# A recurrent step on four engines: 1-z on ScalarE, its product with n on GpSimd

## The chip, the cores and the metric

The kernel runs on one Trainium2 chip, on 8 cores, each with a part of the batch of its own and no traffic between them. A core has five engines that matter here: TensorE (PE in the profile), VectorE (DVE), ScalarE (ACT), GpSimd (POOL) and the queue that starts transfers (SP). Each runs its instructions in order and waits for the others by semaphores. The metric is the device time of the slowest core in microseconds; lower is better.

## The reference

The input is 128 graphs of 128 nodes with 128 features, and their adjacency matrices. Four residual blocks follow one another: a gated graph network of three recurrent steps, two graph attentions, and a transformer layer. The change is in the first block:

```python
def _gru_cell(inp, h, w_ih, w_hh, b_ih, b_hh):
    gi = inp @ w_ih.T + b_ih
    gh = h @ w_hh.T + b_hh
    i_r, i_z, i_n = jnp.split(gi, 3, axis=-1)
    h_r, h_z, h_n = jnp.split(gh, 3, axis=-1)
    r = jax.nn.sigmoid(i_r + h_r)
    z = jax.nn.sigmoid(i_z + h_z)
    n = jnp.tanh(i_n + r * h_n)
    return (1.0 - z) * n + z * h
...
for i in range(L):                                  # L = 3
    m = jnp.einsum('bnd,de->bne', h, weight[i])
    aggr = jnp.einsum('bst,bsd->btd', A, m)         # A: adjacency != 0
    h = _gru_cell(aggr, h, w_ih, w_hh, b_ih, b_hh)
```

## The kernel before

Each core has 16 graphs, in four sets of four. A set is a tile of 128 partitions and 512 columns (4 graphs x 128), features on the partitions, nodes along the columns. Two sets at a time are worked on as two streams, s = 0 and 1, for three steps k each; then come the next two sets (turn t). That makes twelve recurrent steps, in the order `ORDER` (line 316): turn, then step, then stream. Each engine has a program of its own that walks through this list, and the order on an engine is as it is written there. A step of one stream thus overlaps with the beginning of the next step of the other.

In a step TensorE (lines 370 to 410) turns the state so that nodes are on the partitions, sums it over the neighbours, and multiplies state and sum by the gate weights; for precision each operand is a high and a low half in 16 bits, so a gate takes three products for either operand. The pre-activations stay in PSUM, scaled by 64: r in bank C or D, z in E or F, the hidden part of n in G or H, the summed part in A or B.

ScalarE (lines 442 to 465) does, for step c: the high half of the aggregate (`agg`, line 448), r (452), z (455), then the two copies of the turned nodes of the *following* step (`take_nodes`, 439), then n as a tanh of `arg` (462). The next thing in its queue is the aggregate of the following step. `take_first` (434) brings in the first state of a set.

VectorE (lines 523 to 561) does: `rn`, the product of r and the hidden part (527); `arg`, plus the summed part (531); then other work that depends on the step: statistics of a set to come (`statistics`, 121, at (k, s) = (0, 1) and (1, 1)), their combination (`aggregate`, 127 and 131, at (1, 0) and (2, 0)), a normalisation of four pieces (`normalise`, 156, tile `norm_z`, at (1, 1) and (2, 1)), an adjacency made to 16 bits (474, in the third steps of the first turn), a result added to x (495), and weights in the first three steps (`wt.other_weights`, `wt.score_weights`, `wt.hidden_weights`). Then `kept`, the product of 1-z and n (552); `agg_low`, the low half of the following step's aggregate (489); `state`, the sum of `kept` and `zh` (557); and the high and low half of the new state (482, 484).

GpSimd (lines 571 to 579) waits for z and makes `zh`, z times the old state (574), and `keep`, 1-z (575). After it, at (1, 0) and (2, 0), it takes an inverse root (145, a power) for a normalisation to come, and in the last four steps it makes a mask (933) from the adjacency, used in the next block. GpSimd has no access to PSUM in this kernel; all its operands are in SBUF.

The waits around the product in the kernel before:

```python
dve.wait_ge(n_ready, c + 1)
dve.wait_ge(keep_ready, c + 1)
nc.vector.tensor_tensor(kept[s][:], keep[s][:], n[s][:], ALU.mult).then_inc(kept_done, 1)
if then:
    agg_low(*then)
dve.wait_ge(zh_ready, c + 1)
dve.wait_ge(kept_done, c + 1)
nc.vector.tensor_tensor(state[s][:], kept[s][:], zh[s][:], ALU.add).then_inc(state_ready, 1)
```

After the twelfth step the state is turned back and added to x, and the attention block, which needs it, begins.

Of the kernel before, what the change touches and what calls it, by code (L numbers as in the profile page):

```python
# [9 lines left out]
P = 128  # L10
# [16 lines left out]
GATE_SCALE = 64.0  # L27
# [144 lines left out]
def weights(nc, mk, io, w, banks):  # L172
# [3 lines left out]
    gp = unpack(gru_pack[:], GRU_PACK)  # L176
# [75 lines left out]

    def gate_biases(dve):
        nc.vector.tensor_tensor(w["b_rz"][:], gp["b_ih"][:, 0:2], gp["b_hh"][:, 0:2], ALU.add)
        nc.vector.tensor_copy(w["b_in"][:], gp["b_ih"][:, 2:3])
        nc.vector.tensor_scalar(w["b_hn"][:], gp["b_hh"][:, 2:3], GATE_SCALE, None, ALU.mult)

# [35 lines left out]
def gated_graph(nc, mk, io, w, x_sb, adj, norm, wt, banks):  # L293
# [135 lines left out]
    def scalar(act):  # L429
        def take_first(m):  # L430
            act.wait_ge(norm.z_turned, GRU + m + 1)
            if m >= STREAMS:
                act.wait_ge(zh_ready, number(m // 2 - 1, 0, m % 2) + 1)
            nc.scalar.activation(first[m % 2][:], r_b[m % 2][:], ACT.Relu).then_inc(first_ready, 1)

        def take_nodes(t, k, s):
            for part in range(2):
                act.wait_ge(nodes_mm, number(t, k, s) * 2 + part + 1)
                inst = nc.scalar.activation(nodes[s][:, part, :], turn_b[s][part], ACT.Copy)
            inst.then_inc(nodes_ready, 1)  # L440

        def run(take_next):
            take_first(0)
            take_nodes(0, 0, 0)
            for t, k, s in ORDER:
                c, then = number(t, k, s), following(t, k, s)
                act.wait_ge(agg_mm, c + 1)
                nc.scalar.activation(agg[s][:, 0, :], agg_b[s][:], ACT.Copy).then_inc(agg_hi_ready, 1)
                if (k, s) == (0, 0):
                    take_first(t * STREAMS + 1)  # L450
                act.wait_ge(r_mm, c + 1)
                nc.scalar.activation(r[s][:], r_b[s][:], ACT.Sigmoid, bias=w["b_rz"][:, 0:1],  # L452
                                     scale=1 / GATE_SCALE).then_inc(r_ready, 1)
                act.wait_ge(z_mm, c + 1)
                nc.scalar.activation(z[s][:], z_b[s][:], ACT.Sigmoid, bias=w["b_rz"][:, 1:2],  # L455
                                     scale=1 / GATE_SCALE).then_inc(z_ready, 1)
                if then:
                    take_nodes(*then)
                else:
                    take_next()  # L460
                act.wait_ge(arg_ready, c + 1)
                nc.scalar.activation(n[s][:], arg[s][:], ACT.Tanh, bias=w["b_in"][:],  # L462
                                     scale=1 / GATE_SCALE).then_inc(n_ready, 1)
                if (k, s) == (STEPS - 1, 0) and t < TURNS - 1:
                    take_first((t + 1) * STREAMS)

        parts = Parts()
        parts.run = run
        return parts

    def vector(dve):
# [35 lines left out]
        def run():  # L507
            wt.marks(dve)
            moments(nc, dve, norm, GRU, x_of(GRU))
            wt.gate_weights(dve)  # L510
            normalise(nc, dve, norm, GRU, columns_of(x_sb, 0))
            moments(nc, dve, norm, GRU + 1, x_of(GRU + 1))
            halve(0, 0, 0)
            wt.gate_biases(dve)
            adjacency(0)
            wt.folded_gates(dve, 0)
            normalise(nc, dve, norm, GRU + 1, columns_of(x_sb, 1))
            agg_low(0, 0, 0)
            for l in range(1, STEPS):
                wt.folded_gates(dve, l)  # L520
            adjacency(1)
            halve(0, 0, 1)
            for t, k, s in ORDER:
                c, then = number(t, k, s), following(t, k, s)
                ahead = GRU + (t + 1) * STREAMS
                dve.wait_ge(r_ready, c + 1)
                nc.vector.scalar_tensor_tensor(out=rn[s][:], in0=hn_b[s][:], scalar=w["b_hn"][:], in1=r[s][:],  # L527
                                               op0=ALU.add, op1=ALU.mult).then_inc(rn_done, 1)
                dve.wait_ge(in_mm, c + 1)
                dve.wait_ge(rn_done, c + 1)  # L530
                nc.vector.tensor_tensor(arg[s][:], agg_b[s][:], rn[s][:], ALU.add).then_inc(arg_ready, 1)  # L531
                if k == 0 and s == 0 and t > 0:
                    result(t * STREAMS - 1)
                if k == STEPS - 1 and s == 1 and t < TURNS - 1:
                    result(t * STREAMS)
                if (k, s) in ((0, 1), (1, 1)):
                    statistics(nc, norm, ahead + k, x_of(ahead + k))
                if (k, s) in ((1, 0), (2, 0)):
                    aggregate(nc, dve, norm, ahead + k - 1)
                if (k, s) in ((1, 1), (2, 1)):  # L540
                    normalise(nc, dve, norm, ahead + k - 1, columns_of(x_sb, (ahead + k - 1) % SETS))
                if (t, k, s) == (0, 0, 0):
                    wt.other_weights(dve)
                if (t, k, s) == (0, 0, 1):
                    wt.score_weights(dve, r_b[0])
                if (t, k, s) == (0, 1, 0):
                    wt.hidden_weights(dve)
                if k == STEPS - 1 and t < TURNS - 1:
                    adjacency((t + 1) * STREAMS + s)
                dve.wait_ge(n_ready, c + 1)  # L550
                dve.wait_ge(keep_ready, c + 1)
                nc.vector.tensor_tensor(kept[s][:], keep[s][:], n[s][:], ALU.mult).then_inc(kept_done, 1)  # L552
                if then:
                    agg_low(*then)
                dve.wait_ge(zh_ready, c + 1)
                dve.wait_ge(kept_done, c + 1)
                nc.vector.tensor_tensor(state[s][:], kept[s][:], zh[s][:], ALU.add).then_inc(state_ready, 1)  # L557
                if k < STEPS - 1:
                    halve(t, k + 1, s)
                elif t < TURNS - 1:  # L560
                    halve(t + 1, 0, s)
# [5 lines left out]
    def gpsimd(pool):  # L567
        def run(mask):
            for s in range(STREAMS):
                inverse_root(nc, pool, norm, w, GRU + s)  # L570
            for t, k, s in ORDER:
                c = number(t, k, s)
                pool.wait_ge(z_ready, c + 1)
                nc.gpsimd.tensor_tensor(zh[s][:], z[s][:], h_of(k, s)[:], ALU.mult).then_inc(zh_ready, 1)  # L574
                nc.gpsimd.tensor_scalar(keep[s][:], z[s][:], -1.0, 1.0, ALU.mult, ALU.add).then_inc(keep_ready, 1)
                if (k, s) in ((1, 0), (2, 0)):
                    inverse_root(nc, pool, norm, w, GRU + (t + 1) * STREAMS + k - 1)
                if c >= len(ORDER) - SETS:
# [1103 lines left out]
def program(nc, io, out):  # L1682
    sems = []
    with ExitStack() as kept:
# [3 lines left out]
        def maker(stack, name):  # L1688
# [2 lines left out]
        banks = {b: kept.enter_context(nc.psum_tensor(f"bank{b}", [P, 512], F32)) for b in "ABCDEFGH"}  # L1691
        x_sb = sb("x_sb", [P, GRAPHS, P])
        w = {k: sb(k, s, F32) for k, s in dict(
            b_rz=[P, 2], b_in=[P, 1], b_hn=[P, 1], W1a2_all=[P, P], W2a1_all=[P, P], W2a2_all=[P, P],
            pack=[P, sum(PACK.values())], row_pack=[P, sum(ROW_PACK.values())],
            ident=[P, P], minus_half=[P, G], bv_all=[P, P], bo_all=[P, P]).items()}
        w.update(unpack(w["pack"][:], PACK))
# [260 lines left out]
```

## Time and profile before

| | us |
|---|---|
| median of 3 runs (245.78, 246.18, 248.93) | 246.18 |
| the profiled execution | 245.68 |
| its span on the slowest core (core 1; all cores 240.2 to 243.8) | 243.8 |
| of it the recurrent steps, from the first `rn` to the end of the last `state` | 21.7 to 91.5 |
| busy over the span: TensorE / VectorE / ScalarE / GpSimd | 206.2 / 194.2 / 146.7 / 75.0 |

The profile is of one execution, on its slowest core; times in it are counted from the start of the span. The chain of waits follows back from the last instruction to what released each one; its shares over the span are TensorE 43%, VectorE 31%, ScalarE 8%, GpSimd 2%, and 9% that the profile puts to nothing. An instruction's duration reaches from its start to its end, and the next one on the same engine may start some tens of ns before that end; the distance from start to start is called its slot here. A bracket behind a row tells how long its engine was idle just before and what released it.

### The profile page before, as it was taken

To read this page: it belongs to the slowest core of one execution; us is meant where nothing else is said; L and a number is where in the kernel's file an instruction comes from. 1 tells how busy PE (TensorE), PEld (TensorE's weight loads), DVE (VectorE), ACT (ScalarE), POOL (GpSimd) and SP (SyncE) were. 2 spreads that over 40 slices of the span, in tenths; PEclk is the share of its full clock that TensorE was granted. 3 is DMA by queue.
4 is the path that set the end of the run, shared out by engine and by line. 5 is a ranking of instruction groups with operands and counts; after the bars stand their busy time and mean duration, and the time that the engine had idled before them with its cause. 6 is when DMAs were issued, how large, how long until landed. Compare 5 with 4: busy or idle time off the path is not lost.

```text
span 243.8 us, 5949 instructions; the slowest of 8 cores (240.2 to 243.8 us)
## 1 busy us (share of the span) xinstructions
PE 206.2 (85%) x2300; PEld 134.2 (55%) x2300; DVE 194.2 (80%) x576; ACT 146.7 (60%) x311; POOL 75.0 (31%) x79
## 2 busy tenths in 40 slices
PE   5777998888999868768778999967989999989980
PEld 1344543445444436556667565744656767867770
DVE  2688999999899986688899998876667689779563
ACT  3028555666655574589787876578446566447630
POOL 3113343433359581111112120079900020131221
PEclk9779999999999997999999999999999999999997
DMA  6991000000000000000000013220000000000111
GB/s 127 259 226 68 3 0 0 3 0 1 3 1 0 0 0 0 3 0 3 3 1 0 0 47 86 67 65 8 3 5 3 3 5 3 0 0 0 46 64 65
DMA packets 4251, 7.13 MB, mean 29 GB/s; under 512 B 640, under 2 KB 2432, under 8 KB 4096
## 3 DMA queue, kind: packets, MB, share of 16 engines
q1 hardware_dynamic: 4224, 6.76, 10.1%
q8 instruction: 18, 0.29, 0.5%
q14 instruction: 9, 0.07, 0.1%
HBM read 4.14 MB, written 1.05 MB: 21 GB/s over the span
## 4 chain that ended last, share of the span: by engine, by line
PE 43%; DVE 31%; issue 9%; ACT 8%; DMA 4%; POOL 2%; DVEq 1%; SPq 0%; POOLq 0%
DMA x_sb<-in_x 4%; DVE norm_z L156 4%; PE bankG L1497 3%; DVE gru_rn L527 3%; DVE gru_split L484 3%; DVE gru_state L557 3%; PE bankF L1273 3%; ACT att_probs L756 2%; DVE gru_kept L552 2%; DVE norm_stats L121 2%; DVE gru_split L482 2%; PE bankH L1284 2%; DVE attn_top L1316 2%; DVE gru_arg L531 2%; PE bankA L1171 1%
## 5 line engine op out<-in xcount | busy, mean ns | idle before, releaser
L145 POOL TENSOR_TENSOR norm_rstd<-norm_vareps,minus_half 128x4 f32<-128x4 f32 x16 | 16.8, 1053 | 54.0 <-DVE norm_vareps L131 54.0
L121 DVE BATCH_NORM_STATS2 norm_stats<-x_sb 128x6 f32<-128x128 f32 x64 | 13.9, 279 | 4.8 <-DMA x_sb<-in_x 4.6
L574 POOL TENSOR_TENSOR gru_zh<-gru_z,gru_state 128x512 f32<-128x512 f32 x8 | 10.2, 1270 | 21.0 <-ACT gru_z L455 21.0
L156 DVE TENSOR_SCALAR norm_z<-x_sb,norm_mv,norm_rstd 128x128 f32<-128x128 f32 x48 | 14.4, 364 | 0.4 <-POOL norm_rstd L145 0.3
L145 POOL TENSOR_TENSOR ffn_norm_rstd<-ffn_norm_vareps,minus_half 128x4 f32<-128x4 f32 x4 | 4.1, 1025 | 30.7 <-DVE ffn_norm_vareps L131 30.7
L1421 POOL TENSOR_TENSOR ffn_rstd<-ffn_vareps,minus_half 128x4 f32<-128x4 f32 (+1 forms) x5 | 5.2, 1031 | 23.2 <-DVE ffn_vareps L1606 23.2
L574 POOL TENSOR_TENSOR gru_zh<-gru_z,gru_first 128x512 f32<-128x512 f32 x4 | 5.1, 1268 | 21.3 <-ACT gru_z L455 21.3
L462 ACT ACTIVATE gru_n<-gru_arg,b_in 128x512 f32<-128x512 f32 x12 | 8.7, 724 | 3.1 <-DVE gru_arg L531 2.9
L452 ACT ACTIVATE gru_r<-bankD,b_rz 128x512 f32<-128x512 f32 x6 | 4.1, 689 | 10.4 <-PE bankD L366 10.4
L1273 PE MATMUL bankF<-attn_probs,v 128*17 128x128 f32 x256 | 10.1, 276 | 0.0
L980 POOL TENSOR_SCALAR h<-h 128x512 f32<-128x512 f32 x4 | 6.0, 1490 | 13.0 <-DVE attn_shift L1332 13.0
L452 ACT ACTIVATE gru_r<-bankC,b_rz 128x512 f32<-128x512 f32 x6 | 4.1, 690 | 9.4 <-PE bankC L366 9.4
L1497 PEld LDWEIGHTS bankG<-pack,ffn_hidden 128*128 128x128 f32 x80 | 9.6, 191 | 0.3
L1497 PE MATMUL bankG<-pack,ffn_hidden 128*128 128x128 f32 x80 | 9.7, 276 | 0.0
L1178 PE MATMUL bankC<-q,k 32*128 32x256 f16 x66 | 9.3, 268 | 0.5 <-issue 0.5
L1297 ACT ACTIVATE attn_probs<-bankE 128x512 f32<-128x512 f32 x10 | 6.0, 596 | 5.8 <-PE bankC L1178 5.7
L1297 ACT ACTIVATE attn_probs<-bankD 128x512 f32<-128x512 f32 x11 | 6.6, 597 | 4.8 <-PE bankE L1178 4.8
L1178 PE MATMUL bankD<-q,k 32*128 32x256 f16 x66 | 9.3, 268 | 0.0
L552 DVE TENSOR_TENSOR gru_kept<-gru_keep,gru_n 128x512 f32<-128x512 f32 x12 | 8.3, 688 | 1.1 <-ACT gru_n L462 0.7
L1316 DVE TENSOR_REDUCE attn_top<-bankB 128x4 f32<-128x512 f32 x10 | 6.8, 684 | 2.8 <-PE bankG L1171 2.8
L1297 ACT ACTIVATE attn_probs<-bankC 128x512 f32<-128x512 f32 x11 | 6.6, 597 | 4.0 <-PE bankD L1178 3.9
L1171 PE MATMUL bankA<-k,q 32*128 32x128 f16 x120 | 8.5, 215 | 0.2 <-issue 0.2
(390 smaller groups left out, 781.9 us busy)
## 6 DMA issues: line engine op xcount, KB each, us to landing
pack<-in_pack SPq DMA_DIRECT2D x1, 1030.5 KB, 10.6
x_sb<-in_x SPq DMA_DIRECT2D x4, 256.0 KB, 10.4
adj<-in_adj SPq DMA_DIRECT2D x4, 256.0 KB, 10.4
attn_turned<-barred SPq DMA_DIRECT2D x8, 96.0 KB, 2.1
out<-ffn_xo SPq DMA_DIRECT2D x3, 256.0 KB, 2.2
wt_gru_pack<-in_gru_pack SPq DMA_DIRECT2D x1, 579.0 KB, 6.1
attn_turned<-barred SPq DMA_DIRECT2D x8, 64.0 KB, 2.4
row_pack<-in_row_pack SPq DMA_DIRECT2D x1, 384.0 KB, 12.2
```

What stands on the lines that cost most here:

```text
L121: nc.vector.bn_stats(norm.stats[i % 2][:, g, :], x[:, graph(g)])
L145: nc.gpsimd.tensor_tensor(norm.rstd[s][:], norm.vareps[s][:], w["minus_half"][:], ALU.pow).then_inc(norm.rstd_ready, 1)
L156: inst = nc.vector.tensor_scalar(z[:, graph(g)], x[:, graph(g)], norm.mv[s][:, g, 0:1], norm.rstd[s][:, g:g + 1], ALU.subtract, ALU.mult)
L462: nc.scalar.activation(n[s][:], arg[s][:], ACT.Tanh, bias=w["b_in"][:], scale=1 / GATE_SCALE).then_inc(n_ready, 1)
L552: nc.vector.tensor_tensor(kept[s][:], keep[s][:], n[s][:], ALU.mult).then_inc(kept_done, 1)
L574: nc.gpsimd.tensor_tensor(zh[s][:], z[s][:], h_of(k, s)[:], ALU.mult).then_inc(zh_ready, 1)
L1171: return nc.tensor.matmul(bank[:, out], q[m][rows, a, 2 * half + g, par], k[m][rows, b, graph(2 * half + g)], start=False, stop=last)
L1178: return nc.tensor.matmul(out.rearrange("p (r n) -> p r n", r=2), k[m][rows, b, graph(2 * half + g)], q[m][rows, a, 2 * half + g], start=F ...
L1273: inst = nc.tensor.matmul(o_b[32 * j:32 * j + HD + 1, graph(pair)], v[:, m * G + 2 * half + g, 2 * pair + par, :], probs[n % RING][:, grap ...
L1297: nc.scalar.activation(probs[n % RING][:], s2_b[n % RING][:], ACT.Exp).then_inc(probs_ready, 1)
L1316: nc.vector.reduce_max(top[m][:, pair, 4 * half:4 * half + 4], by_graph(query_bank(n)[:]), AX.X).then_inc(top_ready, 1)
L1497: inst = nc.tensor.matmul(out_bank(f, g)[:, graph(g)], hidden[s][:, b, graph(g)], w["Wff2_T"][:, b, :], start=first and b == 0 and g == gr ...
```

## The change

`keep`, 1-z, is no longer made from z by GpSimd (`z * -1 + 1`) but by ScalarE, as the sigmoid of the negated argument, straight from the PSUM bank of z, between the copies of the following step's nodes and n. It needs the negated sum of the two biases, made once by VectorE at the start. The product `kept` moves from VectorE to GpSimd, with its two waits; there it stands behind `zh` and ahead of the inverse root and the mask. VectorE's waits for n and for `keep` go with it; its wait for `kept_done` ahead of `state` stays.

```diff
--- before.py
+++ after.py
@@ -252,6 +252,8 @@
 
     def gate_biases(dve):
         nc.vector.tensor_tensor(w["b_rz"][:], gp["b_ih"][:, 0:2], gp["b_hh"][:, 0:2], ALU.add)
+        nc.vector.scalar_tensor_tensor(out=w["b_keep"][:], in0=gp["b_ih"][:, 1:2], scalar=-1.0, in1=gp["b_hh"][:, 1:2],
+                                       op0=ALU.mult, op1=ALU.subtract)
         nc.vector.tensor_copy(w["b_in"][:], gp["b_ih"][:, 2:3])
         nc.vector.tensor_scalar(w["b_hn"][:], gp["b_hh"][:, 2:3], GATE_SCALE, None, ALU.mult)
 
@@ -458,6 +460,8 @@
                     take_nodes(*then)
                 else:
                     take_next()
+                nc.scalar.activation(keep[s][:], z_b[s][:], ACT.Sigmoid, bias=w["b_keep"][:],
+                                     scale=-1 / GATE_SCALE).then_inc(keep_ready, 1)
                 act.wait_ge(arg_ready, c + 1)
                 nc.scalar.activation(n[s][:], arg[s][:], ACT.Tanh, bias=w["b_in"][:],
                                      scale=1 / GATE_SCALE).then_inc(n_ready, 1)
@@ -547,9 +551,6 @@
                     wt.hidden_weights(dve)
                 if k == STEPS - 1 and t < TURNS - 1:
                     adjacency((t + 1) * STREAMS + s)
-                dve.wait_ge(n_ready, c + 1)
-                dve.wait_ge(keep_ready, c + 1)
-                nc.vector.tensor_tensor(kept[s][:], keep[s][:], n[s][:], ALU.mult).then_inc(kept_done, 1)
                 if then:
                     agg_low(*then)
                 dve.wait_ge(zh_ready, c + 1)
@@ -572,7 +573,9 @@
                 c = number(t, k, s)
                 pool.wait_ge(z_ready, c + 1)
                 nc.gpsimd.tensor_tensor(zh[s][:], z[s][:], h_of(k, s)[:], ALU.mult).then_inc(zh_ready, 1)
-                nc.gpsimd.tensor_scalar(keep[s][:], z[s][:], -1.0, 1.0, ALU.mult, ALU.add).then_inc(keep_ready, 1)
+                pool.wait_ge(keep_ready, c + 1)
+                pool.wait_ge(n_ready, c + 1)
+                nc.gpsimd.tensor_tensor(kept[s][:], keep[s][:], n[s][:], ALU.mult).then_inc(kept_done, 1)
                 if (k, s) in ((1, 0), (2, 0)):
                     inverse_root(nc, pool, norm, w, GRU + (t + 1) * STREAMS + k - 1)
                 if c >= len(ORDER) - SETS:
@@ -1691,7 +1694,7 @@
         banks = {b: kept.enter_context(nc.psum_tensor(f"bank{b}", [P, 512], F32)) for b in "ABCDEFGH"}
         x_sb = sb("x_sb", [P, GRAPHS, P])
         w = {k: sb(k, s, F32) for k, s in dict(
-            b_rz=[P, 2], b_in=[P, 1], b_hn=[P, 1], W1a2_all=[P, P], W2a1_all=[P, P], W2a2_all=[P, P],
+            b_rz=[P, 2], b_in=[P, 1], b_keep=[P, 1], b_hn=[P, 1], W1a2_all=[P, P], W2a1_all=[P, P], W2a2_all=[P, P],
             pack=[P, sum(PACK.values())], row_pack=[P, sum(ROW_PACK.values())],
             ident=[P, P], minus_half=[P, G], bv_all=[P, P], bo_all=[P, P]).items()}
         w.update(unpack(w["pack"][:], PACK))
```

## Rows read from the trace of the kernel before

**Rows 1.** windows: length, busy us (count) of PE, PEld, DVE, ACT, POOL, clock

```profile
21.66:91.47 69.81, 60.88 (x406) 32.11 (x404) 65.15 (x145) 43.71 (x75) 34.63 (x32) 1.00 0.00 1
```

**Rows 2.** groups by line, 10 to 100 us: busy us, mean ns

```profile
L574 POOL TENSOR_TENSOR gru_zh<-gru_z,gru_state 128x512 f32<-128x512 f32 x8 | 10.2, 1270 | 21.0 <-ACT gru_z L455 21.0
...
L145 POOL TENSOR_TENSOR norm_rstd<-norm_vareps,minus_half 128x4 f32<-128x4 f32 x6 | 6.7, 1122 | 9.2 <-DVE norm_vareps L131 9.2
...
L452 ACT ACT_TABLE_LOAD x1 | 1.3, 1283 | 0.0
...
L256 DVE TENSOR_SCALAR b_hn<-wt_gru_pack 128x1 f32<-128x1 f32 x1 | 0.1, 144 | 0.0
```

**Rows 3.** timeline, ScalarE and VectorE, step 7: start us, duration us

```profile
59.11 0.59 ACT L439 ACTIVATE gru_nodes<-bankF 128x512 f16<-128x512 f16 x1
...
59.59 0.72 ACT L462 ACTIVATE gru_n<-gru_arg,b_in 128x512 f32<-128x512 f32 x1
...
60.40 0.69 DVE L552 TENSOR_TENSOR gru_kept<-gru_keep,gru_n 128x512 f32<-128x512 f32 x1 [0.44 <-ACT gru_n L462]
...
61.95 0.68 DVE L557 TENSOR_TENSOR gru_state<-gru_kept,gru_zh 128x512 f32<-128x512 f32 x1
```

**Rows 4.** timeline, ScalarE and VectorE, step 4

```profile
38.96 0.68 ACT L455 ACTIVATE gru_z<-bankF,b_rz 128x512 f32<-128x512 f32 x1
...
40.16 0.60 ACT L439 ACTIVATE gru_nodes<-bankE 128x512 f16<-128x512 f16 x1
...
40.43 0.69 DVE L531 TENSOR_TENSOR gru_arg<-bankB,gru_rn 128x512 f32<-128x512 f32 x1
...
41.16 0.72 ACT L462 ACTIVATE gru_n<-gru_arg,b_in 128x512 f32<-128x512 f32 x1 [0.40 <-DVE gru_arg L531]
...
41.82 1.10 DVE L156 TENSOR_SCALAR norm_z<-x_sb,norm_mv,norm_rstd 128x128 f32<-128x128 f32 x4
...
42.83 0.68 DVE L552 TENSOR_TENSOR gru_kept<-gru_keep,gru_n 128x512 f32<-128x512 f32 x1
...
44.04 0.68 DVE L557 TENSOR_TENSOR gru_state<-gru_kept,gru_zh 128x512 f32<-128x512 f32 x1
```

**Rows 5.** timeline, GpSimd and VectorE, steps 11, 12; first `norm_z` also alone

```profile
84.75 1.93 POOL L933 TENSOR_SCALAR links<-adj 128x512 bf16<-128x512 int32 x1
...
87.39 1.27 POOL L574 TENSOR_TENSOR gru_zh<-gru_z,gru_state 128x512 f32<-128x512 f32 x1 [0.72 <-ACT gru_z L455]
...
88.23 1.93 DVE L156 TENSOR_SCALAR norm_z<-x_sb,norm_mv,norm_rstd 128x128 f32<-128x128 f32 x4
...
88.23 0.52 DVE L156 TENSOR_SCALAR norm_z<-x_sb,norm_mv,norm_rstd 128x128 f32<-128x128 f32 x1
...
90.86 0.69 DVE L557 TENSOR_TENSOR gru_state<-gru_kept,gru_zh 128x512 f32<-128x512 f32 x1
```

**Rows 6.** timeline, all three engines, step 3

```profile
34.04 0.61 ACT L439 ACTIVATE gru_nodes<-bankF 128x512 f16<-128x512 f16 x1
...
34.99 0.62 POOL L575 TENSOR_SCALAR gru_keep<-gru_z 128x512 f32<-128x512 f32 x1
...
35.17 0.46 DVE L131 TENSOR_SCALAR norm_vareps<-norm_mv 128x4 f32<-128x4 f32 x1
...
35.99 0.69 DVE L246 SCALAR_TENSOR_TENSOR Wff<-pack,Wff 128x512 f16<-128x512 f32 x1
...
37.80 0.68 DVE L557 TENSOR_TENSOR gru_state<-gru_kept,gru_zh 128x512 f32<-128x512 f32 x1
```

**Rows 7.** timeline, VectorE and GpSimd, step 9

```profile
71.72 0.69 DVE L552 TENSOR_TENSOR gru_kept<-gru_keep,gru_n 128x512 f32<-128x512 f32 x1
...
71.79 1.49 POOL L145 TENSOR_TENSOR norm_rstd<-norm_vareps,minus_half 128x4 f32<-128x4 f32 x1 [0.17 <-DVE norm_vareps L131]
```

**Rows 8.** timeline, ScalarE and VectorE, step 2

```profile
27.98 0.61 ACT L439 ACTIVATE gru_nodes<-bankE 128x512 f16<-128x512 f16 x1
...
31.52 0.68 DVE L557 TENSOR_TENSOR gru_state<-gru_kept,gru_zh 128x512 f32<-128x512 f32 x1
```

## The prediction

> **What bounds the kernel now.** I number the recurrent steps 1 to 12 in the order in which they run. I read the chain of waits first: between 20 and 91 us it goes mostly through VectorE. The table by stretch agrees: VectorE is busy 65.15 of 69.81 us, TensorE 60.88, ScalarE 43.71, GpSimd 34.63 [rows 1]. VectorE works in order, so in a step a microsecond taken off its queue counts only if what it waits for next is there as much earlier. Then I read the instructions in order of time around the end of a step: after `arg` VectorE does other work (statistics, a normalisation, an adjacency), then `kept`, then `agg_low` of the next step, then `state`. Each of the last three holds a slot of 0.6 us: in step 4 the two slots from `kept` to `state` are 42.83 to 44.04 [rows 4].
>
> **The change, part by part.** Taken off VectorE: 12 slots of 0.6 us, 7.3 us in all, if nothing is late. Added to ScalarE: 12 sigmoids from PSUM; the nearest row is `z` itself, 0.68 us [rows 4], of which 0.11 overlap with the next instruction (the copy at 59.11 lasts 0.59, n starts 0.48 after it) [rows 3]: slots of 0.57, 6.8 us. On GpSimd 12 instructions of 0.62 us [rows 6] leave and 12 products come; the product of the same shape there, `zh`, takes 1.27 us in every row [rows 2]. GpSimd gains 12 x 0.65 = 7.8 us on 34.63, far from full. The bias at the start is one more 128x1 instruction; its neighbour takes 0.14 us [rows 2], at most 0.1 us on the path.
>
> The new path is n, then 1.27 us on GpSimd, then `state`. First, n itself. ScalarE now runs the new sigmoid between the second copy of the nodes and n. The second copy holds 0.48 us (59.11 to 59.59) [rows 3], the sigmoid 0.57, so n starts no sooner than 1.05 us after the second copy. It also starts no sooner than 0.73 us after `arg` (40.43 to 41.16, after 0.40 us of idling) [rows 4]; that idling covers most of the sigmoid where `arg` is late. Then 0.72 us for n and 0.09 us until a waiting engine starts (59.59 + 0.72 = 60.31, `kept` starts at 60.40) [rows 3], 1.27 for the product, 0.10 to VectorE: **`state` starts 2.18 us after n starts**, or when VectorE has done `agg_low`, if that is later. Behind n in ScalarE's queue stands the copy of the next aggregate, which `agg_low` waits for; its delay stays under that of `state`. The rest of the kernel follows the last `state`, so I add up the shifts of `state`.
>
> *Short steps (1, 7, 8, 9; other work up to 0.9 us).* Step 7: the second copy starts at 59.11, n at 60.16, `state` at 62.34 instead of 61.95 [rows 3]: 0.39 us later. Before, VectorE hid the wait under its own product; now it idles for GpSimd's. The other three give 0.35 each: **+1.44**.
>
> *Steps with long other work and no shared port (2, 5, 11).* Step 2: copy 27.98, n 29.03, `state` 31.21 instead of 31.52 [rows 8]: -0.31. Step 5 +0.05, since its n and next aggregate move by 0.05. Step 11 about 0: VectorE waits for r after it anyway. **-0.26**.
>
> *Step 3.* n at 35.09, `state` at 37.27 instead of 37.80 [rows 6]: -0.53, if GpSimd starts its product at 35.90 unhindered. But there VectorE runs a two-input instruction from SBUF, of 0.69 us. Two rows bear on that. A GpSimd power that began 0.07 us after such an instruction took 1.49 us, where the mean of its kind is 1.12 in the same stretch [rows 2, 7]. And a VectorE instruction on 128x4 elements, begun while GpSimd's 0.62 us instruction ran, took 0.46 us and ended 0.02 us after it [rows 6]. The two engines hinder each other. With the product put behind it, `state` is at 37.72: **-0.08**; the bound on the other side is -0.53.
>
> *Steps with a normalisation (4, 6, 10, 12).* Step 4: GpSimd wants to start at 41.21 + 0.81 = 42.02, amid the four `norm_z` (41.82 to 42.83, slots of 0.25). Without hindrance `state` would come 0.61 earlier, at 43.43. But in step 12 the same four take 1.93 us instead of 1.10 while GpSimd runs [rows 4, 5]: the first alone takes 0.52 us, and GpSimd's next instructions slip in between the others. With its own 0.35 us (1.10 less three slots) taken off, it was let in at 88.40, about 0.25 before the end of `zh` at 88.66. I put the product of step 4 after the first `norm_z`, at 42.08; the other three run from 43.10 to 43.85, `agg_low` to 44.45, `state` 0.41 later than now. Had the product to wait for all four, it would be 0.16 later, so the order matters little. Worked the same way, the others give +0.44, +0.10 (there GpSimd already delays the four now) and, for step 12, +0.41: the mask of 1.93 us [rows 5] now comes after the product and pushes `zh` by 0.9. Four steps: **+1.36**; free of hindrance they would give -1.2, as step 6 can gain nothing (r is bound by TensorE there).
>
> What a page says is a sentence beside this. The Trainium skill (SBUF — State Buffer, "Who interferes with whom") has VectorE and GpSimd share one pair of ports, locked for a whole instruction of either, the second fully blocked; the rows agree in kind, but show the release 0.25 us early. By the strict rule VectorE would lose 0.25 us more in each of the four steps, and the sum would be 1 us higher.
>
> **Sum:** 1.44 - 0.26 - 0.08 + 1.36 + 0.07 (bias) = +2.5 us. The profiled execution took 245.7 us, 0.5 below the median of the runs shown, 246.2; with +2.5 these give 248.2 and 248.7. I forecast **248.4 us**, 1% slower, within the 2% (4.9 us) that I take as the least that can be told from no change.
>
> **Rivals.**
> (a) *No hindrance between GpSimd and VectorE.* Then 1.44 - 0.31 + 0.05 - 0.53 - 1.2 + 0.07 = -0.5 us, 245.5: not slower. For it: `zh` is 1.27 us in all rows [rows 2] beside VectorE's work on PSUM; against it: [rows 5 to 7]. It decides if `norm_z` of step 4 still takes 1.10 us with the product beside it, at once.
> (b) *Slower by over 2%: the lock holds all VectorE work, `agg_low` and the statistics included.* Then `agg_low` can't lie under the product: in seven steps it starts when the product lets go, 0.81 + 1.27 - 0.25 = 1.83 us after n, and `state` 0.61 later: 0.26 more than above, 1.8 us in all; in step 2 the rest of the other work also waits, 0.7 us more. That is +5.0 us, 250.7 to 251.2 by the two starting points. Against it: `zh` runs beside `arg`, which has one operand in PSUM, without either growing. It passes 2% once `agg_low` starts only after the product in most steps.
> (c) *GpSimd's queue becomes late in steps 9 to 12*, where product, power, mask and `zh` stand in one line: 1.27 + 1.12 + 1.93 + 1.27 = 5.6 us of a step of some 5.5. With the power stretched to 1.49 as in [rows 7], 0.4 above its mean, and the mask as much, `state` of steps 10 and 12 would slip another 0.8 us each: 2.5 + 1.6 = +4.1, 249.8 to 250.3. Against it: GpSimd sits idle for 0.72 us ahead of the last `zh` now [rows 5], and the masks are not needed until the next block.
> (d) *The table of ScalarE is loaded anew for the added sigmoid.* 1.28 us each would ruin it, but one load stands before the first r and none between sigmoid and tanh [rows 2]; nothing is added.
> (e) *All slots are won:* -7.3 us, 239. It needs the product to lie under `agg_low` alone, 0.6 us against 2.18; excluded but for a far faster product.
>
> **How the numbers follow.** Forecast (+1.2 to +3.5) 0.55; (a), with half measures, 0.24; (c) 0.09; (b) 0.09, nearly all over 2%; (d) and (e) and the unforeseen 0.03, split. The range reaches from 245.2, where (a) lies on the profiled execution, to 250.5, where (c) ends; it leaves out (b) and (e). Faster by over 2%: 0.02; within: 0.87; slower: 0.11.
>
> **What would show it.** In the changed profile: n starts 1.05 us after the second copy in steps 7 and 8; `state` waits for GpSimd's product in the short steps, with VectorE idle 0.3 to 0.8 us ahead of it; `agg_low` follows the other work at once; `norm_z` of steps 4 and 12 grows by about a microsecond, or the product does. I am wrong if `norm_z` keeps 1.10 us with a product of 1.27 beside it (then a), if `agg_low` grows (then b), or if the product takes much other than 1.27 us.

## The result and the profile after

The changed kernel is slower by 1.6%: the ratio of its time to that of the kernel before is 1.0158, 95% interval 1.0115 to 1.0202. The median of its five runs is 250.9 us (249.4 to 251.2); the ratio leaves out disturbed runs of either kernel, and 1.0158 of 246.18 is 250.1. So it moved the way that was forecast, by 3.9 us instead of 2.5; 250.1 is inside the range given (245.2 to 250.5; the median of the runs lies just above it), but 3.9 is above what the forecast's own mechanism was to cost at most (3.5). The profiled execution took 250.9 us, its span on the slowest core (core 3) 249.1.

The first lines of the page of the changed kernel: busy us by engine, the granted clock of TensorE in 40 slices, the shares of the chain, and the two groups that are new or wait newly.

```profile
PE 209.7 (84%) x2300; PEld 136.5 (55%) x2300; DVE 189.5 (76%) x565; ACT 152.7 (61%) x323; POOL 82.8 (33%) x79
...
PEclk9999999999999996579999999999999999999996
...
PE 48%; DVE 21%; ACT 16%; issue 6%; POOL 3%; DMA 3%; DVEq 0%; POOLq 0%; SPq 0%
...
L578 POOL TENSOR_TENSOR gru_kept<-gru_keep,gru_n 128x512 f32<-128x512 f32 x12 | 15.7, 1306 | 12.0 <-ACT gru_n L466 12.0
...
L558 DVE TENSOR_TENSOR gru_state<-gru_kept,gru_zh 128x512 f32<-128x512 f32 x12 | 8.2, 687 | 2.5 <-POOL gru_kept L578 2.4
```

VectorE is busy 4.7 us less than the 194.2 before (12 products less, but longer normalisations), ScalarE 6.0 more, GpSimd 7.8 more. VectorE's share of the chain fell from 31% to 21%; GpSimd's product is in it now, with 3%. The product's mean is 1306 ns, and `state` waits 2.4 us for it in total. And the clock has a dent, 6, 5 and 7 tenths in three slices from 93 to 112 us, behind the recurrent steps.

The time divides well at two marks that all cores show: the start of the first `rn` and the start of the last `state`. The first stretch, before the marks, is loading; the second is the twelve steps, and it is the same on all cores to 0.04 us (but for core 1 of the kernel before, 69.20); the third is the rest of the kernel. Medians over the eight cores, worked out from VectorE's rows of each core:

| us | to the first `rn` | the steps | the rest | the rest, longest core |
|---|---|---|---|---|
| before | 20.76 | 68.94 | 152.25 | 153.05 |
| changed | 20.93 | 71.34 | 153.24 | 156.16 |

**The steps cost +2.40 us** (forecast: +2.46, and 0.07 for the bias ahead of them; the 0.17 that the first stretch is longer can't be told from nothing, as that stretch took 20.4 to 21.2 us in the other runs too). The rest costs another 1.0 us on the median core and some 3 us on the slowest one, which is the one that counts; the forecast had nothing there.

How the 2.40 us come about, step by step: the shift of the start of `state`, counted from the first `rn`, changed kernel less kernel before, as growth from one step to the next, from the medians over the cores.

| step | 1 | 2 | 3 | 4 | 5 | 6 | 7 | 8 | 9 | 10 | 11 | 12 |
|---|---|---|---|---|---|---|---|---|---|---|---|---|
| forecast | .35 | -.31 | -.08 | .41 | .05 | .44 | .39 | .35 | .35 | .10 | 0 | .41 |
| measured | .33 | -.40 | .06 | .44 | .05 | .13 | .34 | .02 | .34 | .44 | .33 | .33 |

(Step 11 has +0.33 at its `state`, but the `rn` after it waits for r, as forecast, and starts with hardly more shift than the one before; step 12 then adds 0.65 from there.)

Step 7 of the changed kernel in order of time, ScalarE, GpSimd and VectorE (start us, duration us); it answers to [rows 3]:

```profile
59.61 0.59 ACT L441 ACTIVATE gru_nodes<-bankF 128x512 f16<-128x512 f16 x1
...
60.09 0.69 ACT L463 ACTIVATE gru_keep<-bankE,b_keep 128x512 f32<-128x512 f32 x1
...
60.66 0.73 ACT L466 ACTIVATE gru_n<-gru_arg,b_in 128x512 f32<-128x512 f32 x1
...
61.53 1.26 POOL L578 TENSOR_TENSOR gru_kept<-gru_keep,gru_n 128x512 f32<-128x512 f32 x1 [1.32 <-ACT gru_n L466]
...
61.91 0.69 DVE L493 TENSOR_TENSOR gru_agg<-bankB,gru_agg 128x512 f16<-128x512 f32 x1 [1.45 <-ACT gru_agg L450]
...
62.90 0.69 DVE L558 TENSOR_TENSOR gru_state<-gru_kept,gru_zh 128x512 f32<-128x512 f32 x1 [0.30 <-POOL gru_kept L578]
```

The second copy, 0.48 us later the new sigmoid, 0.57 later n: 1.05 us, as worked out. The product waits for n, takes 1.26 us, and VectorE, done with `agg_low`, stands idle for 0.30 us until it is there. From n to `state` it is 2.24 us, 2.18 were forecast. Most of VectorE's idling lies one instruction earlier: `agg_low` waits 1.45 us for ScalarE's copy of the aggregate, which stands behind the new sigmoid and n.

Step 4, which answers to [rows 4], and step 6:

```profile
41.82 2.12 DVE L156 TENSOR_SCALAR norm_z<-x_sb,norm_mv,norm_rstd 128x128 f32<-128x128 f32 x4
...
42.09 1.26 POOL L578 TENSOR_TENSOR gru_kept<-gru_keep,gru_n 128x512 f32<-128x512 f32 x1 [1.29 <-ACT gru_n L466]
...
43.87 0.68 DVE L493 TENSOR_TENSOR gru_agg<-bankA,gru_agg 128x512 f16<-128x512 f32 x1
...
44.47 0.68 DVE L558 TENSOR_TENSOR gru_state<-gru_kept,gru_zh 128x512 f32<-128x512 f32 x1
...
53.96 1.11 DVE L156 TENSOR_SCALAR norm_z<-x_sb,norm_mv,norm_rstd 128x128 f32<-128x128 f32 x4
...
54.87 1.66 POOL L578 TENSOR_TENSOR gru_kept<-gru_keep,gru_n 128x512 f32<-128x512 f32 x1 [1.32 <-ACT gru_n L466]
...
54.98 0.42 DVE L478 TENSOR_SCALAR gru_A<-adj 128x512 f16<-128x512 int32 x1
...
56.63 0.69 DVE L558 TENSOR_TENSOR gru_state<-gru_kept,gru_zh 128x512 f32<-128x512 f32 x1 [0.52 <-POOL gru_kept L578]
```

In step 4 the product starts at 42.09, after the first of the four `norm_z`, and the second (42.07 to 43.43) stands until it is nearly over: 2.12 us for the four instead of 1.10. Nothing of VectorE's slot is saved. In step 6 n is late, so the product comes when the four are all but done; there it is the product that grows, to 1.66 us, and VectorE's adjacency keeps its 0.42.

Step 12 of the changed kernel, which answers to [rows 5], with TensorE's wait for the last state as its last row:

```profile
89.92 1.26 POOL L575 TENSOR_TENSOR gru_zh<-gru_z,gru_state 128x512 f32<-128x512 f32 x1
...
89.96 3.36 DVE L156 TENSOR_SCALAR norm_z<-x_sb,norm_mv,norm_rstd 128x128 f32<-128x128 f32 x4
...
91.15 1.26 POOL L578 TENSOR_TENSOR gru_kept<-gru_keep,gru_n 128x512 f32<-128x512 f32 x1
...
93.25 0.68 DVE L558 TENSOR_TENSOR gru_state<-gru_kept,gru_zh 128x512 f32<-128x512 f32 x1
...
93.98 0.66 PE L363 MATMUL bankB<-ident,gru_state 128*128 128x128 f32 x4 [2.10 <-DVE gru_state L558]
```

The same wait in the kernel before, by the same view:

```profile
91.61 0.66 PE L361 MATMUL bankB<-ident,gru_state 128*128 128x128 f32 x4 [1.46 <-DVE gru_state L557]
```

`zh`, pushed back by the mask, and the product run one after the other beside the normalisation, which takes 3.36 us instead of 1.93. TensorE's wait for the last state grows from 1.46 to 2.10 us, and behind it its granted clock falls to the lower of its two levels, 1.2 GHz of 2.4 (0.50 from 97 to 107 us on the slowest core), on six of eight cores; in the kernel before it falls on three, for a shorter time.

### The profile page after: what moved, and what is told of

Its sections match the earlier page's. It is cut to its first block, busy times and chain, and to the rows that moved or that the text cites. A ratio compares the mean times of both kernels' runs of the same rounds, so it can differ in the third digit from the quotient of the medians.

```text
span 249.1 us, 5950 instructions; the slowest of 8 cores (241.7 to 249.1 us)
## 1 busy us (share of the span) xinstructions
PE 209.7 (84%) x2300; PEld 136.5 (55%) x2300; DVE 189.5 (76%) x565; ACT 152.7 (61%) x323; POOL 82.8 (33%) x79
## 3 DMA queue, kind: packets, MB, share of 16 engines
HBM read 4.14 MB, written 1.05 MB: 21 GB/s over the span
## 4 chain that ended last, share of the span: by engine, by line
PE 48%; DVE 21%; ACT 16%; issue 6%; POOL 3%; DMA 3%; DVEq 0%; POOLq 0%; SPq 0%
DMA wt_gru_pack<-in_gru_pack 3%; ACT att_probs L759 3%; DVE norm_z L156 3%; PE bankG L1500 3%; POOL gru_kept L578 3%; PE bankF L1276 3%; DVE gru_split L488 2%; DVE gru_state L558 2%; ACT gru_nodes L441 2%; PE bankC L166 2%; PE bankH L1287 2%; ACT att_new L774 2%; DVE attn_top L1319 2%; ACT gru_n L466 2%; PE bankA L1174 1%
## 5 line engine op out<-in xcount | busy, mean ns | idle before, releaser
L145 POOL TENSOR_TENSOR norm_rstd<-norm_vareps,minus_half 128x4 f32<-128x4 f32 x16 | 16.2, 1011 | 56.2 <-DVE norm_vareps L131 56.2
L578 POOL TENSOR_TENSOR gru_kept<-gru_keep,gru_n 128x512 f32<-128x512 f32 x12 | 15.7, 1306 | 12.0 <-ACT gru_n L466 12.0
L156 DVE TENSOR_SCALAR norm_z<-x_sb,norm_mv,norm_rstd 128x128 f32<-128x128 f32 x48 | 17.9, 436 | 0.1
L983 POOL TENSOR_SCALAR h<-h 128x512 f32<-128x512 f32 x4 | 6.0, 1490 | 13.0 <-DVE attn_shift L1335 13.0
L558 DVE TENSOR_TENSOR gru_state<-gru_kept,gru_zh 128x512 f32<-128x512 f32 x12 | 8.2, 687 | 2.5 <-POOL gru_kept L578 2.4
```

Source lines behind the costliest of these rows:

```text
L145: nc.gpsimd.tensor_tensor(norm.rstd[s][:], norm.vareps[s][:], w["minus_half"][:], ALU.pow).then_inc(norm.rstd_ready, 1)
L156: inst = nc.vector.tensor_scalar(z[:, graph(g)], x[:, graph(g)], norm.mv[s][:, g, 0:1], norm.rstd[s][:, g:g + 1], ALU.subtract, ALU.mult)
L578: nc.gpsimd.tensor_tensor(kept[s][:], keep[s][:], n[s][:], ALU.mult).then_inc(kept_done, 1)
```

## The experiments

A summary first; the texts follow. "Clock" counts the cores, of eight, whose mean granted clock was below 1.00 in the 25 us behind the last `state`, and the lowest of them; "wait" is TensorE's wait for the last state, alike on the eight cores to 0.04 us. Medians of the steps are over the eight cores. The last two kernels ran once, with no time of the kernel before that they could be compared with, so only their steps and their wait are used.

| kernel | steps, us | wait, us | clock | ratio to before (95%) |
|---|---|---|---|---|
| before | 68.94 | 1.46 | 3, 0.93 | |
| changed | 71.34 | 2.10 | 6, 0.73 | 1.0158 (1.0115 to 1.0202) |
| keep_only | 68.27 | 1.14 | 1, 0.93 | 0.9996 (0.9961 to 1.0031) |
| product_only | 72.05 | 2.46 | 6, 0.80 | 1.0204 (1.0146 to 1.0262) |
| product_after_norm | 72.66 | 2.77 | 7, 0.80 | 1.0277 (1.0218 to 1.0336) |
| after_filled | 71.35 | 0 | 0 | 1.0103 (1.0044 to 1.0163) |
| before_gap | 70.16 | 2.67 | 8, 0.80 | 1.0122 (1.0070 to 1.0175) |
| before_filled | 68.94 | 0.32 | 0 | 0.9981 (0.9947 to 1.0015) |
| keep_filled | 68.27 | 0 | 0 | 0.9931 (0.9900 to 0.9962) |
| light_product | 71.15 | 2.22 | 6, 0.73 | 1.0141 (1.0050 to 1.0232) |
| light_two | 66.84 | 0.93 | 1, 0.93 | none |
| one_step | 68.08 | 0 | 0 | none |

### The two halves

keep_only, against the changed kernel:

```diff
 # VectorE
+                dve.wait_ge(n_ready, c + 1)
+                dve.wait_ge(keep_ready, c + 1)
+                nc.vector.tensor_tensor(kept[s][:], keep[s][:], n[s][:], ALU.mult).then_inc(kept_done, 1)
                 if then:
 # GpSimd
-                pool.wait_ge(keep_ready, c + 1)
-                pool.wait_ge(n_ready, c + 1)
-                nc.gpsimd.tensor_tensor(kept[s][:], keep[s][:], n[s][:], ALU.mult).then_inc(kept_done, 1)
```

> Half of the change: 1-z by ScalarE as in the changed kernel, the product of 1-z and n back on VectorE, where it was. Theory (the loss sits in the product on GpSimd): the stretch from the first rn to the last state, 68.94 us before and 71.34 changed on the median core, comes back to 68.6 to 69.4. Short steps lose up to 0.57 us where n waits for the new sigmoid (step 7), steps 3, 9 and 12 win some, as GpSimd no longer makes 1-z beside VectorE. norm_z of step 12 falls from 1.93 to under 1.6 us. Rival (the loss is the longer ScalarE queue): the stretch stays at 70.5 or more.

The steps take 68.27 us, 0.67 less than before. Step 7 loses 0.19, steps 3, 10 and 12 win 0.27, 0.41 and 0.38 (step 9, named among the winners, wins nothing); `norm_z` of step 12 takes 1.6 us. So the sigmoid on ScalarE is no loss at all; with GpSimd relieved it is a small gain in the steps, which the ratio of the whole can't show. (The 68.27 lies 0.33 below the favourable end of what was expected.)

product_only, against the kernel before:

```diff
 # VectorE
-                dve.wait_ge(n_ready, c + 1)
-                dve.wait_ge(keep_ready, c + 1)
-                nc.vector.tensor_tensor(kept[s][:], keep[s][:], n[s][:], ALU.mult).then_inc(kept_done, 1)
 # GpSimd, behind zh and 1-z
+                pool.wait_ge(keep_ready, c + 1)
+                pool.wait_ge(n_ready, c + 1)
+                nc.gpsimd.tensor_tensor(kept[s][:], keep[s][:], n[s][:], ALU.mult).then_inc(kept_done, 1)
```

> The other half: 1-z stays on GpSimd, the product goes there too, behind zh and 1-z. Theory (the path n, 1.27 us on GpSimd, state is what costs, and ScalarE's sigmoid adds 0 to 0.57 us to it in a step): the stretch of the steps is between the two, 70.0 to 71.0 us; in the short steps 1, 7, 8 and 9 VectorE still idles ahead of state for the product, norm_z of step 4 still grows to about 2.1 us. Rival (ScalarE's sigmoid alone is the loss): the stretch is at 69 or less.

The steps take 72.05 us. That is a miss, as I had expected them between the two kernels, and they are 0.71 longer than with the whole change; the whole is slower than before by 2.0%. The product alone is the loss, and more than the loss. Step 3 shows why it is more (GpSimd, then VectorE):

```profile
35.17 1.38 POOL L575 TENSOR_TENSOR gru_kept<-gru_keep,gru_n 128x512 f32<-128x512 f32 x1
...
35.46 1.64 DVE L246 SCALAR_TENSOR_TENSOR Wff<-pack,Wff 128x512 f16<-128x512 f32 x1
```

Counted from `rn`, n starts 0.38 us earlier here than in the changed kernel, as no sigmoid stands ahead of it, and the product 0.28 earlier; VectorE comes to its instruction with two operands in SBUF 0.45 us later, one of its small instructions being hindered by 1-z on GpSimd as in [rows 6]. So the product begins *ahead* of that instruction, which takes 1.64 us instead of 0.69. In the changed kernel the order is the other way, and the product pays 0.1 us:

```profile
35.87 0.69 DVE L246 SCALAR_TENSOR_TENSOR Wff<-pack,Wff 128x512 f16<-128x512 f32 x1
...
36.32 1.37 POOL L578 TENSOR_TENSOR gru_kept<-gru_keep,gru_n 128x512 f32<-128x512 f32 x1 [0.96 <-ACT gru_n L466]
```

Step 3 has +0.81 here and +0.06 there. Step 6 has +0.35 instead of +0.13, as the product starts amid the four `norm_z` and not behind them (2.06 us instead of 1.11).

### Does the hindrance go away if the two are kept apart?

```diff
                 pool.wait_ge(n_ready, c + 1)
+                if (k, s) in ((1, 1), (2, 1)):
+                    pool.wait_ge(norm.z_ready, GRU + (t + 1) * STREAMS + k)
```

> The changed kernel; in steps 4, 6, 10 and 12 GpSimd's product also waits until VectorE's four norm_z are done. Theory (the two engines hinder each other on their way to SBUF): norm_z of step 4 falls from 2.12 back to 1.10 us although GpSimd does the same work, the product starts about 0.8 us later, and state of step 4 comes at +0.2 instead of +0.43 us against the kernel before; steps 10 and 12 likewise within 0.3 of the changed kernel; the stretch of the steps is 70.8 to 71.6. Rival (no hindrance, norm_z is long for another reason): norm_z stays above 1.5 us in step 4, and the wait only adds, 72.5 or more.

VectorE, GpSimd, GpSimd, VectorE in steps 4 and 5:

```profile
40.82 1.11 DVE L156 TENSOR_SCALAR norm_z<-x_sb,norm_mv,norm_rstd 128x128 f32<-128x128 f32 x4
...
42.09 1.26 POOL L580 TENSOR_TENSOR gru_kept<-gru_keep,gru_n 128x512 f32<-128x512 f32 x1 [2.30 <-DVE norm_z L156]
...
44.35 1.38 POOL L575 TENSOR_TENSOR gru_zh<-gru_z,gru_state 128x512 f32<-128x512 f32 x1 [0.99 <-ACT gru_z L457]
...
44.65 1.63 DVE L488 TENSOR_TENSOR gru_split<-gru_state,gru_split 128x512 f16<-128x512 f32 x1
```

`norm_z` is back at 1.11 us with the same work on GpSimd: its length came from the overlap. But the time got worse: the stretch of 72.66 us lies where the rival had put it (72.5 or more), not the theory (70.8 to 71.6), though the rival's other sign, a `norm_z` above 1.5 us, did not come. `state` of step 4 is at +0.43, not +0.2, since the product starts 0.16 us after the last `norm_z` and takes all of its 1.26. And `agg_low`, now early, brings r and z of the next step early, so `zh` of step 5 begins just ahead of VectorE's low half (two operands in SBUF), which takes 1.63 us instead of 0.69: +1.02 in step 5. The collision was not removed but moved to the next pair. So `zh` hinders VectorE too when the order is unlucky, as it did beside the normalisation of step 12 in the kernel before [rows 5].

### How much hangs on the length of the product?

light_product, against the changed kernel (light_two has `0.5, 0.0, ALU.mult, ALU.add`):

```diff
-                nc.gpsimd.tensor_tensor(kept[s][:], keep[s][:], n[s][:], ALU.mult).then_inc(kept_done, 1)
+                nc.gpsimd.tensor_scalar(kept[s][:], n[s][:], 0.5, None, ALU.mult).then_inc(kept_done, 1)
```

> The changed kernel with GpSimd's product replaced by n times a constant, one operand instead of two, some 0.62 us instead of 1.27; the factor 1-z is left out of the computation. Theory (state waits for n plus the length of GpSimd's instruction): in the short steps 1, 7 and 9 state comes 0.3 us earlier than in the kernel before instead of 0.34 later, or as soon as agg_low is done; the stretch of the steps falls from 71.34 to 68 to 69.2 us; norm_z of step 4 falls from 2.12 to some 1.4. Rival (the hand-over between engines costs, not the length): the short steps lose more than 0.2 us still, the stretch is at 70.5 or more.

The expectation missed: the instruction with one operand and one operation took 1.50 us, longer than the product. Step 1 shifts by 0.58 instead of 0.34: the 0.24 that the instruction is longer come out one to one.

> As the run with one operand in GpSimd's product, but written as a multiplication and an addition (n times 0.5 plus 0), the form that took 0.62 us as 1-z in the kernel before, where the multiplication alone took 1.50 us; the factor 1-z is left out of the computation. Theory (state follows n by 0.97 us plus the length of GpSimd's instruction): step 1 comes 0.24 us later at 1.50, 0.65 earlier at 0.62 than the changed kernel, until agg_low binds: a shift of -0.1 to 0.1 us against the kernel before, not 0.34; the stretch of the steps 67.5 to 69.3 us. Rival (the hand-over costs whatever the length): a shift of 0.2 or more in step 1, a stretch of 70.5 or more.

Step 1 of light_product, GpSimd and VectorE in order of time:

```profile
23.34 1.50 POOL L578 TENSOR_SCALAR gru_kept<-gru_n 128x512 f32<-128x512 f32 x1 [1.01 <-ACT gru_n L466]
...
24.94 0.69 DVE L558 TENSOR_TENSOR gru_state<-gru_kept,gru_zh 128x512 f32<-128x512 f32 x1 [0.55 <-POOL gru_kept L578]
```

The same of light_two, where the instruction is written with two operations:

```profile
23.16 0.62 POOL L578 TENSOR_SCALAR gru_kept<-gru_n 128x512 f32<-128x512 f32 x1 [1.01 <-ACT gru_n L466]
...
23.51 0.69 DVE L493 TENSOR_TENSOR gru_agg<-bankB,gru_agg 128x512 f16<-128x512 f32 x1 [1.00 <-ACT gru_agg L450]
...
24.12 0.68 DVE L558 TENSOR_TENSOR gru_state<-gru_kept,gru_zh 128x512 f32<-128x512 f32 x1
```

With 0.62 us `state` follows `agg_low` without a wait, step 1 is at -0.07, and the steps take 66.84 us, 2.1 less than before and 0.7 less than the range expected. Moving work off VectorE would pay in the steps, if what is put in its place were as short as what covers it; this instruction leaves out the factor 1-z, so no run shows that with the whole computation. (Of the 2.1, 0.67 come with 1-z on ScalarE alone, as keep_only shows.)

### The part behind the steps

before_gap and before_filled, against the kernel before; after_filled and keep_filled have the same matmuls, 14 and 7 of them:

```diff
 # before_gap, VectorE, ahead of the last product
+                if not then:
+                    for spare in rn:
+                        nc.vector.tensor_tensor(spare[:], keep[s][:], n[s][:], ALU.mult)
 # before_filled, TensorE, ahead of g.to_nodes(SETS - 1)
+            pe.wait_ge(arg_ready, len(ORDER))
+            for _ in range(7):
+                nc.tensor.matmul(agg_b[1][:, 0:3 * P], w["ident16"][:], w["whh"][:, 0, :], start=True, stop=True)
```

> The kernel before with two VectorE products more (0.6 us each, their results unused) ahead of the last product of the twelfth step, so that only the last state comes 1.2 us later and TensorE waits 2.7 us for it instead of 1.46. Theory (the wait itself lowers TensorE's clock in the attention): the stretch of the steps is 70.1 us; in the 25 us behind it the granted clock is 0.93 or less on five or more of the eight cores, as low as 0.80 on one or two; the time is up by more than the 1.2 us put in, by 2 to 4 us (ratio 1.008 to 1.016). Rival (the clock is a draw that has nothing to do with this wait): three cores or fewer lose clock there, as before, and the time is up by 1.2 us (1.005).

> The changed kernel; TensorE runs 14 matmuls of 384 columns whose result is overwritten, in the 2.1 us in which it waits for the last state. Theory (the part of the loss behind the steps, 153.2 against 152.3 us on the median core and up to 156.2 on the slowest, is TensorE's clock at half after that wait): the stretch of the steps stays at 71.3, in the 25 us behind it the granted clock of all cores is at 0.93 or above (0.73 on two cores changed, 0.93 to 1.00 before), and the time falls by 1 to 2 us, to some 1.008 to 1.012 of the kernel before. Rival (the clock fell by chance, or for the idle times that come later in the attention): the clock is as mixed as before the filling, and the time stays at 1.014 to 1.02.

> The kernel before with the same seven matmuls in the wait of 1.46 us for the last state. Theory: the stretch of the steps stays at 68.94 us, no core loses clock in the 25 us behind it (three of eight did, at 0.93), and the time falls by 0 to 1 us, ratio 0.996 to 1.000. Rival: the clock is as mixed as before, no change.

> 1-z by ScalarE, the product on VectorE, and seven matmuls of TensorE (result overwritten) in its wait for the last state. Theory: the stretch of the steps at 68.3 us as without the matmuls, the clock of all cores at 1.00 in the 25 us behind it; 244 to 245.5 us, ratio 0.993 to 0.999. Rival (the clock behind the steps was lost on few cores there anyway): no difference to the same kernel without the matmuls, 0.9996.

TensorE's wait for the last state in before_gap, and its page's granted clock in 40 slices of the slowest core:

```profile
93.10 0.66 PE L361 MATMUL bankB<-ident,gru_state 128*128 128x128 f32 x4 [2.67 <-DVE gru_state L560]
...
PEclk9779999999999995899999999988999999999997
```

The added matmuls that stand in that wait in after_filled, and its clock:

```profile
91.90 2.44 PE L431 MATMUL bankB<-whh,ident 128*128 128x384 f16 x14
...
PEclk9999999999999999999999999959999999999996
```

The clock of keep_filled:

```profile
PEclk9999999999999999999999999959999999999996
```

In before_gap nothing but the last state is late, by 1.20 us, and all eight cores lose clock behind it; the ratio of 1.0122 is 3.0 us (1.7 to 4.3), so some 1.8 us came on top of what was put in. In after_filled the clock stays at its upper level on all cores behind that wait, and the kernel is at 1.0103, that is 2.5 us (1.1 to 4.0), which fits the 2.40 of the steps. Before_filled lost no clock there either, but its ratio can't be told from 1. The dent that is left in the slice from about 160 to 167 us is in a later stage, and some cores of every kernel have it: between 160 and 185 us the mean granted clock falls to 0.88 on one core of the kernel before, and to 0.86 on one of the changed one, if not on the slowest core of either.

What the lower clock costs a core can be read from the rows. From the last `state` to VectorE's first addition to x in the attention it is, on the 96 cores of the twelve kernels, by the core's mean granted clock in the 25 us:

| granted clock | 1.00 | 0.93 | 0.86 | 0.80 | 0.73 |
|---|---|---|---|---|---|
| us | 13.4 to 13.8 | 14.9 to 15.5 | 16.1 to 16.7 | 17.2 to 17.5 | 18.9 to 19.2 |

That addition on core 3 of the changed kernel (clock 0.73), whose last `state` started at 93.25, then the last `state` and the addition on its core 5 (clock 1.00):

```profile
112.17 0.69 DVE L883 SCALAR_TENSOR_TENSOR x_sb<-att_e,att_x_pos 128x512 f32<-128x512 f32 x1
...
91.06 0.68 DVE L558 TENSOR_TENSOR gru_state<-gru_kept,gru_zh 128x512 f32<-128x512 f32 x1
...
104.51 0.69 DVE L883 SCALAR_TENSOR_TENSOR x_sb<-att_e,att_x_pos 128x512 f32<-128x512 f32 x1
```

So the two cores at 0.73, one of them the slowest, paid 5.4 to 5.5 us each. The time of the kernel rises by less, since cores of the kernel before lose clock there too: three at 0.93, the slowest among them, 1.5 to 1.7 us each.

keep_filled, 1-z by ScalarE with the filled wait, is the one kernel clearly faster than the kernel before, by 0.7%. That the matmuls are what parts it from keep_only (0.9996) is not shown: in keep_only's profile only one core lost clock there, and the intervals of the two (0.9900 to 0.9962 and 0.9961 to 1.0031) just overlap.

### The product on GpSimd where it has cover

```diff
 # keep_filled, the product of step 2 (c == 1) alone on GpSimd
+                if c == 1:
+                    pool.wait_ge(keep_ready, c + 1)
+                    pool.wait_ge(n_ready, c + 1)
+                    nc.gpsimd.tensor_tensor(kept[s][:], keep[s][:], n[s][:], ALU.mult).then_inc(kept_done, 1)
```

VectorE makes the product in the other eleven steps.

> 1-z by ScalarE, the seven matmuls in the last wait, the product on VectorE in all steps but the second, where other work of 1.8 us lies between arg and agg_low and none of it shares a port with GpSimd. Theory: the second step alone gains 0.3 to 0.4 us, the others are as without it; the stretch of the steps 67.8 to 68.0 instead of 68.27 us. Rival (the gain of a step is lost again in the next): 68.2 or more.

The steps take 68.08 us, between what the theory and the rival expected: step 2 gains 0.40, but step 3 gains 0.06 instead of 0.27, since its `rn` waits for r, which moved up less than `state`. 0.19 us of 0.40 stay.

## Why the prediction was right or wrong

**n behind the new sigmoid, and 2.18 us from n to `state`: right.** 1.05 and 2.24 us in the rows of step 7; light_product and light_two show that `state` follows the length of GpSimd's instruction one to one, down to the point where `agg_low` binds. The four short steps were to give 1.44; they gave 0.33 + 0.34 + 0.02 + 0.34 = 1.03. The one that missed is step 8: I shifted ScalarE's copies along with VectorE, but r comes relatively sooner once VectorE is late, so the copies end sooner, and n starts 0.79 us after `arg` where I had 1.1. One of the signs named did not come either: `agg_low` does not follow the other work at once, but waits 0.56 to 1.45 us for ScalarE's copy of the aggregate in steps 1, 5, 7, 8, 9 and 11, and VectorE's idling ahead of `state` in the short steps is at the low end of the 0.3 to 0.8 us, 0.3.

**Hindrance between GpSimd and VectorE: right in kind and sum, wrong in places.** Step 4 came as worked out to 0.03 us, the product entering after the first of the four. Step 6 was to cost 0.44 and cost 0.13, as there the product came last and waited itself. Step 10 was to cost 0.10 and cost 0.44: its four take 2.44 us, 1.0 more than before, where I had set the delay by the mask off against the new one (one of the four still takes 0.65 us beside the mask, as one took 0.64 before). Sum of the four normalisation steps, with step 12 counted from the `rn` before it: 0.44 + 0.13 + 0.44 + 0.65 = 1.66 against 1.36. Too small by 0.30 here, too large by 0.41 there, and 0.05 in the others, gave 2.40 for 2.46; that closeness is in part luck.

The rule of the Trainium skill (SBUF — State Buffer, "Who interferes with whom") that the second to issue is blocked, and that a VectorE instruction with two operands in SBUF is among those concerned, agrees with these runs: 0.69 became 1.64 and 1.63 us behind `kept` and behind `zh`. That the second waits for the whole of the first agrees only nearly: in step 4 the second `norm_z`, 0.33 us long by itself, ended 0.08 us after the product, so by the recorded times it was let in some 0.25 us before the product's end, as in [rows 5]; by the strict rule step 4 would have come 0.25 us later than it did. Where VectorE came first, the product grew by 0.1 to 0.4 us (1.37 and 1.66). `agg_low`, with an operand in PSUM, kept its 0.69 us beside the product throughout, so rival (b) is out as a mechanism.

**"The rest of the kernel follows the last `state`": this step failed.** The sum stopped at the last `state` and took the rest as fixed. It isn't: the wait that the sum itself lengthened, TensorE's for that state, is followed by a lower clock, and the attention stage pays for it. It cost about 1.5 us of the 3.9 (3.9 less the 2.40 of the steps; after_filled gives 1.0158 less 1.0103, 1.4 us, with intervals that overlap). That the clock is what costs is shown core by core, 13.4 to 13.8 us at 1.00 and 18.9 to 19.2 at 0.73; how much of it reaches the kernel's time is known only as roughly as these two figures. The trace before could have told: there too the clock falls behind the steps, on three cores, after a wait of 1.46 us. The range held the result only because it had been stretched for rival (c), which did not come.

**The rivals.** (a), no hindrance: out, by `norm_z` at 2.12 us and back at 1.11 when kept apart. (b): its mechanism is out, as said. (c): the time, +3.9, is nearly its +4.1, but not by its way: `zh` of step 12 was pushed back as in the forecast, not beyond it, and the product of step 10 started on time. (d): one table load before r, none between, keep_only has the sigmoid at no cost. (e): out; light_two, with the short instruction that leaves out 1-z, won 2.1 of the 7.3 us.

## What to carry to other kernels

An instruction moved from an engine that works in order to a slower one pays only if the new path (operand ready, the longer instruction, the hand-over) is no longer than the work that the old engine still has ahead of the result; work that out for each place in the loop, not on a mean, since here it was from -0.4 to +0.4 us. Count too what the moved instruction then runs beside: here VectorE's instructions with two operands in SBUF, and its normalisation, took turns with GpSimd's, and a wait that avoids one such pair can push the next two together. And where the last result of a stage comes later, ask what TensorE does in that wait, for the clock of the next stage is part of the price.

## What the runs showed of the hardware

GpSimd's multiplication by a constant, 128x512 in 32 bits, took 1.50 us with one operation and 0.62 us with two (times 0.5, plus 0); the kernel's own maximum with a constant there, one operation (L983), takes 1.49. A wait of TensorE of 2.1 to 2.8 us at the start of the attention was followed by a granted clock at the lower level on six to eight cores, a wait of 0.9 to 1.5 us on one to three; where the wait was filled, wholly or down to 0.32 us, no core lost clock there. The shorter waits of 0.6 to 0.8 us that follow in the attention were there in all of them.
